# Two logarithms together, both exponentials together: reordering the last norm of a four-layer kernel's first stage

## Chip, cores and metric

One core of one Trainium2 chip runs the whole program in one launch. The metric is device time in microseconds; the time of a kernel is the median of several executions. A profile is one further execution, and its views (page, timeline, windows, waits) speak of that one.

## What is computed

The reference is four layers on a residual of 4 x 256 tokens by 256 channels. Each layer is an attention and a feed-forward block, and each block's input is "conditioned" by a bidirectional scan over a side tensor. Cut to what this case touches:

```
def cond(r, k, v, w, u, time_emb):            # side sums, one per block, eight in all
    nf, df = forward scans of (exp(k) * v, exp(k)); nb, db = the same backward
    num = nf + nb - exp(k) * v + exp(u + k) * v
    den = df + db - exp(k) + exp(u + k)
    return sigmoid(r) * num / max(den, 1e-8) * (0.8 + 0.2 * tf)
def attn0(x):                                  # linear attention with decay
    qkv = rmsnorm(x) @ ternary(qkv_w).T
    out = chunked scan over q, k, v
    return rmsnorm(rmsnorm(out)) @ ternary(proj_w).T
x = x + attn0(cond(x, side, side, w0, u0, temb))
x = x + ffn0(cond(x, side, side, w1, u1, temb))
...                                            # three more layers
```

## The kernel before

The program is written by hand, engine by engine: one function per stage and engine, each engine runs its instructions in the order in which they are written, and engines wait for one another by counters (`wait_ge`, `then_inc`). Activations lie as 128 channels by 1024 tokens, two such channel tiles; a "half" is 512 tokens, the width of one PSUM bank. There are eight stages, one per block. At the end of each the engines meet: TensorE, GpSimd, ScalarE and VectorE each signal their arrival (`arrive`), and none goes on to the next stage, SyncE with its loads included, before all four have (`leave`). Between the two, ScalarE computes the sigmoid of the new residual and VectorE multiplies it with the next block's factor.

The first stage (`linear_...`) is the first attention. Its main loop has 16 units and one more pass; `n` counts the passes. The result of a group of four units stands in bank 6, is scaled by 0.25 and copied to `m.o`. The last norm needs the sum over channels of the squares: TensorE multiplies squares by a weight matrix (`m.wsq`) into bank 2 (line 913, two matmuls, the second of them from the square of bank 6, kept in `m.qs[0]`). ScalarE makes the inverse root of that as exp(-0.5 ln(x)) (`norm_root`, lines 298 and 300), VectorE scales `m.o` with it (`linear_apply`, line 698), TensorE projects (`mm`, line 159, from `l_o` and `l_wp`, into banks 3 and 4), VectorE adds to the residual (line 332).

Beside this runs background work on the side sums of the next block, as generators that are stepped a few instructions at a time between the units. A job is one channel tile of one block: `wkv_vector` on VectorE (16 scans, then additions of forward and backward sums, lines 195 to 213, and the factor, line 226), `wkv_scalar` on ScalarE (an exponential, line 231, then the denominator's logarithm, line 237, and exp(-x) of it, line 243, so the inverse). There are fourteen jobs in all, two per block but the first; the first stage runs two of them, `wkv_db` being the denominator and `wkv_nb` the numerator. `run_out` runs what is left of a generator. Before the change ScalarE's third step of the last pass is the logarithm and inverse of the second job, so they stand ahead of the square of bank 6. Functions whose tables differ need a table load on ScalarE, which the compiler puts ahead of the instruction.

`keep_busy` issues matmuls of a matrix of ones into a bank that nobody reads.

## Time and profile before

| | |
|---|---|
| median of 3 executions | 1629.18 us (1627.47 to 1632.87) |
| the profiled execution | 1629.31 us, of which the span of the profile is 1628.1 us |
| busy, share of the span: TensorE | 1464.5 us (90%) |
| VectorE | 1202.9 us (74%) |
| ScalarE | 890.5 us (55%) |
| GpSimd | 371.1 us (23%) |
| mean granted TensorE clock | 0.965 of full |

The first stage ends at about 147 us, the fifth runs from about 676 to 1060 us. Timeline rows name an instruction by the line of the kernel, its operation, the tile that it writes and those that it reads (buffer numbers left out), with a count where neighbours are merged; an fp32 matmul leaves two records, so "x8" of such are four matmuls. In brackets stands the idle time ahead of the instruction and who ended it. PEclk is the granted clock of TensorE as a share of the full 2.4 GHz, 0.50 being 1.2 GHz. An instruction's listed end can lie some 0.08 us behind the start of the next, since neighbours on an engine overlap a little.

### The profile page before, as it was taken

How to read it: one execution, taken by the hardware profiler on the slowest of the kernel's cores; microseconds unless marked ns; L12 is line 12 of the kernel's file. 1: busy time of each engine (PE TensorE's matmuls, PEld its weight loads, DVE VectorE, ACT ScalarE, POOL GpSimd, SP SyncE). 2: the span in 40 equal slices, each digit the busy share in tenths (PEclk: the TensorE clock that was granted, in tenths of full speed). 3: DMA queues.
4: the chain of work that ended last, by engine and by line, in shares of the span. 5: the costliest groups of instructions: out<-in, count | busy, mean ns of one | idle time of the engine just before them, and what ended most of it. 6: DMA issues, size and time to landing. Idle time of an engine off the chain costs nothing.

```text
span 1628.1 us, 16550 instructions
## 1 busy us (share of the span) xinstructions
PE 1464.5 (90%) x5269; PEld 789.8 (49%) x5280; DVE 1202.9 (74%) x1962; ACT 890.5 (55%) x1604; POOL 371.1 (23%) x239
## 2 busy tenths in 40 slices
PE   5886999999899999988999999767888888999998
PEld 2444465577444444444555555333233333477776
DVE  8784686466476367588898988686999999656655
ACT  6454286456233123468787878476866534245443
POOL 1000432160100001000000000020489876023332
PEclk9996999999899999999999999887999999999999
DMA  4001793350400000221121212102000000111110
GB/s 136 1 1 42 266 328 129 81 108 1 155 0 0 0 16 1 73 61 56 27 74 24 77 21 83 48 1 85 0 1 0 1 1 0 55 44 45 55 44 27
DMA packets 45942, 88.18 MB, mean 54 GB/s; under 512 B 10208, under 2 KB 27552, under 8 KB 43552
## 3 DMA queue, kind: packets, MB, share of 16 engines
q1 hardware_dynamic: 40768, 61.42, 13.1%
q0 software_dynamic: 5088, 25.69, 4.5%
q8 instruction: 44, 0.72, 0.2%
q14 instruction: 42, 0.34, 0.1%
HBM read 70.44 MB, written 7.22 MB: 48 GB/s over the span
## 4 chain that ended last, share of the span: by engine, by line
PE 34%; DVE 9%; ACT 6%; issue 4%; POOL 4%; PEldq 1%; DMA 0%; POOLq 0%; DVEq 0%; SPq 0%; ACTq 0%; PEld 0%
PE bank L159 25%; PE bank L3282 3%; POOL s_bu L3177 3%; DVE s_bu L2997 2%; PE bank L2522 2%; PE bank L2498 1%; DVE s_bu L2992 1%; PE bank L3208 1%; DVE g_p L2169 1%; PE bank L2509 1%; DVE g_th L2188 1%; PEldq L147 1%; POOL q_t L2745 1%; DVE q_g L2727 0%; ACT g_p L2335 0%
## 5 line engine op out<-in xcount | busy, mean ns | idle before, releaser
L3177 POOL TENSOR_TENSOR s_bu<-s_rep,s_du 128x1024 f32<-128x1024 f32 x64 | 150.5, 2356 | 88.7 <-ACT s_rep L3045 52.7
L2992 DVE TENSOR_TENSOR_SCAN s_bu<-bank,s_bu 128x1024 f32<-128x1024 f32 x64 | 146.0, 2282 | 4.7 <-POOL s_bu L3177 2.7
L159 PE MATMUL bank<-e_xs,e_wsp 128*128 128x512 f32 x528 | 127.7, 391 | 0.7 <-issue 0.7
L3282 PE MATMUL bank<-s_bu,ident 128*128 128x512 f32 x256 | 123.1, 603 | 0.7 <-DVE s_dl L2949 0.2
L3061 ACT ACTIVATE bank<-s_dl,s_an 128x510 f32<-128x510 f32 x128 | 82.8, 683 | 53.1 <-DVE s_bu L2992 53.1
L2745 POOL TENSOR_TENSOR q_t<-q_t,q_g 128x704 f32<-128x704 f32 x8 | 13.7, 1718 | 429.0 <-ACT q_t L2790 429.0
L159 PEld LDWEIGHTS bank<-e_xs,e_wsp 128*128 128x128 f32 x528 | 99.0, 188 | 22.8 <-issue 1.9
L159 PE MATMUL bank<-r_am,r_b 128*128 128x512 f32 x240 | 106.0, 592 | 1.4 <-DVE r_am L1789 1.4
L1855 ACT ACTIVATE r_sl<-bank 128x512 f32<-128x512 f32 x28 | 16.7, 598 | 128.7 <-PE bank L159 128.6
L159 PE MATMUL bank<-conditioned,g_wqk 128*128 128x512 f32 x160 | 79.6, 623 | 8.0 <-ACT g_th L2360 7.8
L3392 DVE TENSOR_TENSOR e_s<-e_s,bank 128x512 f32<-128x512 f32 (+1 forms) x50 | 34.3, 686 | 68.8 <-ACT e_s L3524 68.7
L3524 ACT ACTIVATE e_s<-bank 128x512 f32<-128x512 f32 (+1 forms) x50 | 30.0, 599 | 96.1 <-PE bank L159 96.1
L2997 DVE TENSOR_TENSOR s_bu<-s_bu,bank 128x1024 f32<-128x1024 f32 x64 | 76.4, 1194 | 1.2 <-PE bank L3208 1.1
L159 PE MATMUL bank<-e_h,e_wdsp 128*128 128x512 f32 x264 | 75.6, 422 | 0.8 <-DVE e_h L3460 0.8
L159 PEld LDWEIGHTS bank<-r_am,r_b 128*128 128x128 f32 x240 | 45.5, 190 | 58.8 <-issue 56.4
L3282 PEld LDWEIGHTS bank<-s_bu,ident 128*128 128x128 f32 x256 | 49.1, 194 | 46.6 <-issue 39.1
L3535 POOL TENSOR_TENSOR e_wsp<-e_wgu,e_wsp 128x512 fp32r<-128x512 f32 x22 | 33.5, 1522 | 157.7 <-ACT e_wsp L3481 157.7
L1875 POOL TENSOR_TENSOR r_ys<-r_y,r_y 128x512 f32<-128x512 f32 x14 | 21.1, 1504 | 198.9 <-DVE r_y L1801 198.9
L2344 ACT ACTIVATE g_p<-g_p,g_st 128x128 f32<-128x128 f32 (+1 forms) x128 | 50.9, 446 | 24.4 <-DVE g_st L2179 24.1
L2335 ACT ACTIVATE g_p<-g_p,g_st 128x128 f32<-128x128 f32 (+1 forms) x128 | 56.5, 444 | 10.8 <-DVE g_st L2172 10.8
L159 PE MATMUL bank<-g_th,g_wo 128*128 128x512 f32 x128 | 59.5, 610 | 1.9 <-DVE g_th L2188 1.8
L3208 PE MATMUL bank<-s_bc,s_pick 96*128 96x512 bf16 x128 | 38.9, 386 | 24.0 <-DVE s_bu L2997 21.0
(529 smaller groups left out, 3521.4 us busy)
## 6 DMA issues: line engine op xcount, KB each, us to landing
g_turn<-g_q SPq DMA_DIRECT2D x64, 128.0 KB, 2.3
e_wgu<-in_e_gu SPq DMA_DIRECT2D x22, 256.0 KB, 2.7
b_vw<-b_values SPq DMA_DIRECT2D x48, 64.0 KB, 3.3
e_wd<-in_e_down SPq DMA_DIRECT2D x22, 128.0 KB, 2.7
r_w<-in_r_w SPq DMA_DIRECT2D x3, 896.0 KB, 8.2
g_wqk<-in_g_qk SPq DMA_DIRECT2D x4, 640.0 KB, 4.0
g_wgv<-in_g_gv SPq DMA_DIRECT2D x4, 640.0 KB, 3.8
g_wo<-in_g_wo SPq DMA_DIRECT2D x4, 512.0 KB, 3.5
```

Of the source, the lines that this page charges most:

```text
L159: last = e.matmul(out, lhs, rhs, start=start and n == 0, stop=stop and n == len(pairs) - 1, skip_group_check=True)
L2335: e.activation(s[:, cols], s[:, cols], ACT.Exp, bias=m.st[:, 0, c + i:c + i + 1], scale=m.SC, accum_out=m.st[:, 1, c + i:c + i + 1]).then_ ...
L2344: e.activation(s[:, cols], s[:, cols], ACT.Copy, scale=m.st[:, 2, c + i:c + i + 1]).then_inc(k["g_normal"].up(), 1)
L2522: e.matmul(grouped_mixed_bank(k, a, j > 0)[:, :], m.v[a % 2][:, tile(2 * b + j // 2)], m.pt[n % 2][:, :], start=j < 2, stop=j != 1, skip_g ...
L2992: e.tensor_tensor_scan(b, flat(k.pairs[n % 2][:, :, :]), b, 0.0, ALU.mult, ALU.add).then_inc(k["s_scanned"].up(), 1)
L2997: e.tensor_tensor(b, b, flat(k.pairs[2][:, :, :]), ALU.mult).then_inc(k["s_weighted"].up(), 1)
L3061: e.activation(banks[2 * (n % 2) + i][:, :].rearrange("p (b t) -> p b t", t=T)[:, :, 1:T], m.dl[:, et, half(h)].rearrange("p (b t) -> p b ...
L3177: e.tensor_tensor(m.bu[n % m.NBU][:, :, :], m.rep[:, 2 * np:2 * np + 2, :], m.du[:, et, half(h)].unsqueeze(1).to_broadcast([P, 2, HALF]), ...
L3208: last = e.matmul(banks[4 + i][:, :], m.pick3[:, x:x + 1].to_broadcast([6 * N, P]), m.bc3[:, half(h)], start=True, stop=True, skip_group_c ...
L3282: summed = e.matmul(banks[6][:, :], k.ident[:, :], m.bu[(n - 1) % m.NBU][:, i, :], start=np == 0 and i == 0, stop=np == m.NP - 1 and i == ...
L3392: e.tensor_tensor(s, s, k.banks[5 + 2 * (n % 2)][0:rows, :], ALU.mult).then_inc(k["e_product"].up(), 1)
L3535: e.tensor_tensor(m.wsp[q % 2][1][:, :, :, :], m.wgu[q % 4][:, :, :, :], m.wsp[q % 2][0][:, :, :, :], ALU.subtract).then_inc(k["e_weights_ ...
```

## The change

Five edits. In `linear_scalar` the last pass steps the background two times, so that the second job's logarithm and inverse are left over; the square of bank 6 and the copy now come first, then the norm's logarithm, the denominator's logarithm, the norm's exponential, the denominator's exponential. In `linear_vector` the scaling of `m.o` stands ahead of what is left of the background, which is the factor. In `linear_tensor` five matmuls of ones stand between the sums and the projection. In `wkv_vector`, for all fourteen jobs, the addition of the denominator trades places with that of the numerator, and the maximum with the product of the side terms.

```diff
--- before.py
+++ after.py
@@ -192,22 +192,22 @@
                 wkv_finish(k, e, jobs[at - 1])
                 yield
         e.wait_ge(k.v_steps.sem, scanned)
-        e.tensor_tensor(nb[:, :], nb[:, :], k.nf[:, :], ALU.add).then_inc(k.v_steps.sem, 1)
-        num = k.v_tick()
-        yield
         e.tensor_tensor(db[:, :], db[:, :], k.df[:, :], ALU.add).then_inc(k.v_steps.sem, 1)
         den = k.v_tick()
+        yield
+        e.tensor_tensor(nb[:, :], nb[:, :], k.nf[:, :], ALU.add).then_inc(k.v_steps.sem, 1)
+        k.v_tick()
         yield
         e.wait_ge(*k["wkv_euk"].at(j + 1))
         e.wait_ge(k.v_steps.sem, den)
         e.tensor_tensor(db[:, :], db[:, :], k.euk[:, :], ALU.add).then_inc(k.v_steps.sem, 1)
         den = k.v_tick()
         yield
+        e.wait_ge(k.v_steps.sem, den)
+        e.tensor_scalar(db[:, :], db[:, :], 1e-8, None, ALU.max).then_inc(k["wkv_den"].up(), 1)
+        yield
         e.tensor_tensor(k.euk[:, :], k.euk[:, :], k.kvg[:, ct, :], ALU.mult).then_inc(k.v_steps.sem, 1)
         own = k.v_tick()
-        yield
-        e.wait_ge(k.v_steps.sem, den)
-        e.tensor_scalar(db[:, :], db[:, :], 1e-8, None, ALU.max).then_inc(k["wkv_den"].up(), 1)
         yield
         e.wait_ge(k.v_steps.sem, own)
         e.tensor_tensor(nb[:, :], nb[:, :], k.euk[:, :], ALU.add).then_inc(k["wkv_num"].up(), 1)
@@ -680,8 +680,8 @@
             step(background, 3)
         if u == 2 and p < 3:
             linear_spread_vector(k, e, p + 1)
+    linear_apply(k, e, 1)
     run_out(background)
-    linear_apply(k, e, 1)
     arrive(k, e)
     for ct in range(CT):
         if ct == CT - 1:
@@ -780,13 +780,18 @@
             e.wait_ge(*k["l0_mixed"].at(n))
             e.mul(m.o[:, (p - 1) % 2, half((p - 1) // 2)], banks[6][:, :], 0.25).then_inc(k["l0_out"].up(), 1)
         if n:
-            step(background, 3)
-    run_out(background)
+            step(background, 3 if n < m.UNITS else 2)
     e.wait_ge(*k["l0_mixed"].at(m.UNITS))
     e.activation(m.qs[0][:, :], banks[6][:, :], ACT.Square, scale=0.25).then_inc(k["l0_squares"].up(), 1)
     e.wait_ge(*k["m0_cleared"].at(16))
     e.mul(m.o[:, 1, half(1)], banks[6][:, :], 0.25).then_inc(k["l0_out"].up(), 1)
-    norm_root(k, e, 1, 1, m.rs, 2.0 ** -23 * 1e-6, banks[2])
+    rs = m.rs[:, half(1)]
+    e.wait_ge(*k["square_sums"].at(4))
+    e.activation(rs, banks[2][:, :], ACT.Ln, scale=1.0 / C, bias=k.eps_col(2.0 ** -23 * 1e-6)).then_inc(k.a_steps.sem, 1)
+    wkv_log(k, e, 1)
+    e.wait_ge(k.a_steps.sem, k.a_tick())
+    e.activation(rs, rs, ACT.Exp, scale=-0.5).then_inc(k["inverse_root"].up(), 1)
+    wkv_invert(k, e, 1)
 
 
 
@@ -912,6 +917,7 @@
         e.wait_ge(*k["l0_squares"].at(c + 1))
         last = e.matmul(banks[2][:, :], m.wsq[:, c, :], a[:, :], start=c == 0, stop=c == CT - 1, skip_group_check=True)
     last.then_inc(k["square_sums"].up(), 1)
+    keep_busy(k, e, banks[7], 5)
     e.wait_ge(*k["normed"].at(4))
     for ct in range(CT):
         mm(e, banks[3 + ct][:, :], [(m.wp[:, c, tile(ct)], m.o[:, c, half(1)]) for c in range(CT)]).then_inc(k["l0_projected"].up(), 1)
```

ScalarE's instructions at the end of the first stage, before (`wkv_db_73` is the denominator, `l_rs` the norm's root, `l_q_90` the square of bank 6):

```order
L747 COPY l_v_97<-bank 128x8x16
L237 ACT_TABLE_LOAD
L237 ACTIVATE wkv_db_73<-wkv_db_73 128x1024
L243 ACT_TABLE_LOAD
L243 ACTIVATE wkv_db_73<-wkv_db_73 128x1024
L786 ACTIVATE l_q_90<-bank 128x512
L788 ACTIVATE l_o<-bank 128x512
L298 ACT_TABLE_LOAD
L298 ACTIVATE l_rs<-bank,eps 128x512
L300 ACT_TABLE_LOAD
L300 ACTIVATE l_rs<-l_rs 128x512
L275 ACT_TABLE_LOAD
```

and now:

```order
L747 COPY l_v_97<-bank 128x8x16
L785 ACTIVATE l_q_90<-bank 128x512
L787 ACTIVATE l_o<-bank 128x512
L790 ACT_TABLE_LOAD
L790 ACTIVATE l_rs<-bank,eps 128x512
L237 ACTIVATE wkv_db_73<-wkv_db_73 128x1024
L793 ACT_TABLE_LOAD
L793 ACTIVATE l_rs<-l_rs 128x512
L243 ACTIVATE wkv_db_73<-wkv_db_73 128x1024
L275 ACT_TABLE_LOAD
```

The square and the copy stand first, the two logarithms share a load and so do the two exponentials.

VectorE from the first residual of the last passes on, before (`wkv_nb_71` the numerator, `wkv_euk` the side terms, `factor_60` the next block's factor, `l_o` what is scaled for the projection):

```order
L332 TENSOR_TENSOR residual<-residual,bank 128x512
L195 TENSOR_TENSOR wkv_nb_71<-wkv_nb_71,wkv_nf 128x1024
L198 TENSOR_TENSOR wkv_db_73<-wkv_db_73,wkv_df 128x1024
L203 TENSOR_TENSOR wkv_db_73<-wkv_db_73,wkv_euk 128x1024
L332 TENSOR_TENSOR residual<-residual,bank 128x512
L206 TENSOR_TENSOR wkv_euk<-wkv_euk,side_gain 128x1024
L210 TENSOR_SCALAR wkv_db_73<-wkv_db_73 128x1024
L213 TENSOR_TENSOR wkv_nb_71<-wkv_nb_71,wkv_euk 128x1024
L226 TENSOR_TENSOR factor_60<-wkv_nb_71,wkv_db_73 128x1024
L698 SCALAR_TENSOR_TENSOR l_o<-l_o,l_w_85,l_rs 128x512 x2
L332 TENSOR_TENSOR residual<-residual,bank 128x512
```

and now:

```order
L332 TENSOR_TENSOR residual<-residual,bank 128x512
L195 TENSOR_TENSOR wkv_db_73<-wkv_db_73,wkv_df 128x1024
L198 TENSOR_TENSOR wkv_nb_71<-wkv_nb_71,wkv_nf 128x1024
L203 TENSOR_TENSOR wkv_db_73<-wkv_db_73,wkv_euk 128x1024
L332 TENSOR_TENSOR residual<-residual,bank 128x512
L207 TENSOR_SCALAR wkv_db_73<-wkv_db_73 128x1024
L209 TENSOR_TENSOR wkv_euk<-wkv_euk,side_gain 128x1024
L213 TENSOR_TENSOR wkv_nb_71<-wkv_nb_71,wkv_euk 128x1024
L698 SCALAR_TENSOR_TENSOR l_o<-l_o,l_w_85,l_rs 128x512 x2
L226 TENSOR_TENSOR factor_60<-wkv_nb_71,wkv_db_73 128x1024
L332 TENSOR_TENSOR residual<-residual,bank 128x512
```

Denominator and numerator additions have changed places, the maximum stands ahead of the product of the side terms, and the factor behind the scaling.

TensorE from the last unit on, before:

```order
L865 MATMUL bank<-l_sm_104,l_v_97 32x128 x8
L870 MATMUL bank<-l_ql_103,l_st_101 128x128
L913 MATMUL bank<-l_k_88,l_wsq 128x512
L913 MATMUL bank<-l_q_90,l_wsq 128x512
L159 MATMUL bank<-l_o,l_wp 128x512 x4
L926 MATMUL bank<-m_wr,conditioned 128x8 x16
```

and now:

```order
L870 MATMUL bank<-l_sm_104,l_v_97 32x128 x8
L875 MATMUL bank<-l_ql_103,l_st_101 128x128
L918 MATMUL bank<-l_k_88,l_wsq 128x512
L918 MATMUL bank<-l_q_90,l_wsq 128x512
L825 MATMUL bank<-ones 128x512 x5
L159 MATMUL bank<-l_o,l_wp 128x512 x4
L932 MATMUL bank<-m_wr,conditioned 128x8 x16
```

Five matmuls of ones stand between the sums and the projection.

## Rows read from the trace of the kernel before

**Rows 1.** Timeline, TensorE, stage's end: start, length, instruction, count [idle before, releaser].
```profile
125.30 0.49 PE L870 MATMUL bank<-l_ql,l_st 128*128 128x128 f32 x2
125.63 1.02 PE L913 MATMUL bank<-l_k,l_wsq 128*128 128x512 f32 x2
134.11 2.08 PE L913 MATMUL bank<-l_q,l_wsq 128*128 128x512 f32 x2 [7.46 <-ACT l_q L786]
140.35 6.07 PE L159 MATMUL bank<-l_o,l_wp 128*128 128x512 f32 x8 [4.17 <-DVE l_o L698]
146.68 1.92 PE L926 MATMUL bank<-m_wr,conditioned 128*128 128x8 f32 x16 [0.26 <-PEq L147]
149.62 3.58 PE L926 MATMUL bank<-m_wr,conditioned 128*128 128x8 f32 x16 [1.02 <-DVE conditioned L282]
```

**Rows 2.** Timeline, ScalarE, end of the first stage, same columns.
```profile
130.15 1.06 ACT L237 ACTIVATE wkv_db<-wkv_db 128x1024 f32<-128x1024 f32 x1 [9.23 <-DVE wkv_db L210]
...
132.51 1.06 ACT L243 ACTIVATE wkv_db<-wkv_db 128x1024 f32<-128x1024 f32 x1
133.48 0.58 ACT L786 ACTIVATE l_q<-bank 128x512 f32<-128x512 f32 x1
133.96 0.59 ACT L788 ACTIVATE l_o<-bank 128x512 f32<-128x512 f32 x1
134.56 1.28 ACT L298 ACT_TABLE_LOAD   x1
136.22 0.69 ACT L298 ACTIVATE l_rs<-bank,eps 128x512 f32<-128x512 f32 x1 [0.38 <-PE bank L913]
136.93 1.28 ACT L300 ACT_TABLE_LOAD   x1
138.22 0.63 ACT L300 ACTIVATE l_rs<-l_rs 128x512 f32<-128x512 f32 x1
```

**Rows 3.** Timeline, VectorE, end of the first stage, same columns.
```profile
124.09 1.22 DVE L195 TENSOR_TENSOR wkv_nb<-wkv_nb,wkv_nf 128x1024 f32<-128x1024 f32 x1
125.23 1.22 DVE L198 TENSOR_TENSOR wkv_db<-wkv_db,wkv_df 128x1024 f32<-128x1024 f32 x1
126.55 1.23 DVE L203 TENSOR_TENSOR wkv_db<-wkv_db,wkv_euk 128x1024 f32<-128x1024 f32 x1
...
129.43 0.68 DVE L210 TENSOR_SCALAR wkv_db<-wkv_db 128x1024 f32<-128x1024 f32 x1
...
133.60 1.23 DVE L226 TENSOR_TENSOR factor<-wkv_nb,wkv_db 128x1024 f32<-128x1024 f32 x1 [2.36 <-ACT wkv_db L243]
138.89 1.41 DVE L698 SCALAR_TENSOR_TENSOR l_o<-l_o,l_w,l_rs 128x512 f32<-128x512 f32 x2 [4.06 <-ACT l_rs L300]
```

**Rows 4.** Windows: length, busy per engine (count), PEclk, DMA share, GB/s.
```profile
36.00:38.00 2.00, 0.94 (x3) 0.49 (x4) 2.00 (x4) 0.00 (x0) 0.00 (x0) 1.00 0.00 0
128.00:130.00 2.00, 0.00 (x0) 0.00 (x0) 2.00 (x3) 0.00 (x0) 0.00 (x0) 1.00 0.00 0
132.00:134.00 2.00, 0.00 (x0) 0.00 (x0) 0.40 (x1) 1.99 (x4) 0.00 (x0) 0.50 0.00 0
148.00:150.00 2.00, 0.98 (x8) 0.89 (x7) 1.23 (x1) 0.24 (x1) 0.00 (x0) 0.64 0.92 280
```

**Rows 5.** Timeline, TensorE, early in the first stage.
```profile
31.95 3.68 PE L820 MATMUL bank<-ones 128*128 128x512 f32 x8
37.06 1.95 PE L159 MATMUL bank<-l_sq,l_wqkv 128*128 128x512 f32 x4 [1.43 <-DVE l_sq L306]
```

**Rows 6.** Timeline, SyncE's queue, the second stage's first load.
```profile
146.50 0.34 SPq L1037 DMA_DIRECT2D m_const<-in_m_const  x1
```

**Rows 7.** Source view of line 237, its waits: releaser, us, times.
```profile
  DVE wkv_db L210: 9.2, 1
```

**Rows 8.** Windows, the fifth stage as a whole.
```profile
676.00:1060.00 384.00, 353.65 (x1186) 188.44 (x1188) 327.17 (x793) 293.14 (x652) 0.00 (x0) 0.96 0.20 58
```

**Rows 9.** Chain that ended last: start, length, what.
```profile
810.46 1.22 DVE wkv_nb L195
```

## The prediction

> **What bounds the kernel now.** The question is not which engine is busiest over the whole run but what ends last at the end of the first stage, because everything of the second stage stands behind it. I read the timelines of that stretch engine by engine: TensorE first, to find where it stands still, then what it stood still for.
>
> TensorE finishes the last unit of the attention (line 870, into bank 6) at 125.30 + 0.49 = 125.79 us and the first of two matmuls of the norm's sums at 126.65; then it does nothing for 7.46 us, until the second one at 134.11, and again nothing for 4.17 us until the projection at 140.35 [rows 1]. What it waits for is on ScalarE. That engine is idle for 9.23 us, until 130.15, and what it waits for is the denominator of the side sums (line 210 on VectorE), not the attention [rows 2]. Only when the logarithm and the exponential of that denominator are done does it square bank 6, at 133.48, although bank 6 was ready at 125.79: 7.7 us of delay that is pure order of instructions. Behind the square the chain is copy, table load, logarithm, table load, exponential (ends at 138.85), then VectorE's scaling at 138.89 for 1.41 us [rows 3], then the projection, which ends at 140.35 + 6.07 = 146.42.
>
> The second thing to see is TensorE's clock. It is granted in full (2.4 GHz) at 128 to 130 us, and at half (1.2 GHz) at 132 to 134 [rows 4]; between the two TensorE had stood idle since 126.65. So the second sum matmul takes 2.08 us where the first took 1.02, and the projection 6.07 us [rows 1], where four matmuls of the same width, in one run at full clock, take 3.68 [rows 5].
>
> Who stands behind the projection? The last arrival at the meeting of the engines is TensorE's, so SyncE issues the second stage's loads at 146.50, 0.08 us after the projection [rows 6], and the second half's residual, sigmoid, product and router logits follow: those logits start at 149.62, 3.2 us after the projection [rows 1]. No transfer was started earlier on a clock of its own in this stretch, so the second stage should move as a block with the projection's end. The chain of waits does not reach back to here: in that view the walk back ends at a transfer of a later stage. The block argument therefore rests on the program's fences and on SyncE's issue time.
>
> **The change part by part.** I build the new end of the stage on the old time axis.
>
> *Square first.* The last logarithm leaves ScalarE's background work (two steps in place of three in the last pass), so nothing waits ahead of bank 6. Square from 125.83 for 0.58 us, to 126.4; the copy for 0.59, to 127.0; the table load for 1.28, to 128.3 [rows 2]. Nobody else waits for ScalarE meanwhile: its next users all stand in this same chain. TensorE's second sum matmul can start when the first ends, 126.65, and takes about the first one's 1.02 at full clock: 127.7. The table load, not the sums, is then the later one, by 0.6 us.
>
> *Logarithms together.* The norm's logarithm is 0.69 us: 128.3 to 129.0. Then comes a new wait: the logarithm of the denominator stands ahead of the norm's exponential, so that exponential, and behind it scaling and projection, now wait for the denominator. When is it ready? Before, it was at 129.43 + 0.68 = 130.11 [rows 3]. In VectorE's new order the product of the side terms stands behind it: 1.14 us less (the distance of two such instructions, 124.09 to 125.23). The two additions of the denominator no longer stand directly behind each other: 125.23 to 126.55 is 1.32 us, so 0.18 less. That gives 128.8, 0.2 us ahead of ScalarE. The logarithm runs 1.06 us, to 130.05; the one load for both exponentials 1.28, to 131.35; the norm's exponential 0.63, to 132.0 [rows 2]; the denominator's exponential, 1.06, follows beside VectorE.
>
> *Scaling ahead of the factor.* VectorE starts the scaling at 132.05 and ends at 133.45 (1.41). The factor, 1.23, moves behind it [rows 3], into the time in which TensorE projects. Its cover is the first half of the projection, 1.84 us; even with the product of the first half behind the first residual VectorE is free again at about 137.2, when the projection ends. If that cover were gone it would cost those 1.2 us.
>
> *Five matmuls of ones.* They fill TensorE from 127.7 for 5 x 0.92 = 4.6 us (3.68 / 4 [rows 5]) to 132.3, ahead of the projection's start at 133.5, and so cost nothing if the clock is full. They leave a pause of 1.2 us. A pause of 1.43 us after four such matmuls, at 37.06, kept the granted clock at 1.00 [rows 4, 5]. So I take the projection at full clock: 133.5 + 3.68 = 137.2. Against 146.42 this is **9.2 us** earlier.
>
> *The clock behind the projection.* At 148 to 150 us the mean granted clock is 0.64 [rows 4]: full for 28% of it, so it fell at about 148.6, 2.1 us after the projection's end. After 126.65 it stayed full for over 3.3 us. In the new run TensorE has been at full clock all along. The second half's sixteen logit matmuls took 3.58 us at half clock, the first half's 1.92 at full [rows 1]; they will run from 3.2 us after the projection. The bounds are 0 and 1.7 us of gain; nearest to neither, I take the middle, **0.8 us**.
>
> *The exchanged additions in all fourteen jobs of side sums.* The same busy time, but other neighbours. Where a maximum stands directly behind the addition that it reads, and the last addition directly behind its product, each costs 0.18 us by the distance above (1.32 against 1.14), and a pair of additions loses its 0.18. Outside the fifth stage I take it as hidden, since the maximum's only reader, ScalarE's logarithm, waited for it once only in the whole run, for the 9.2 us above [rows 7]. In the fifth stage VectorE is busy 327 of 384 us [rows 8], and the chain that ended last passes over the first of these additions [rows 9]. Three of its four jobs get two new stalls each, 3 x 0.36 = 1.1 us, and the pieces between other VectorE work change length by some 0.5 us either way. Bounds -0.5 to +2.5 us; I take **+0.5**, since TensorE is the one that is nearly full there (354 of 384 us).
>
> The Trainium skill, VectorE: DVE Perf Modes, section "The DRAIN you can't avoid", says that chaining instructions through a semaphore costs nothing beyond the pipeline flush that each has anyway. The 1.32 against 1.14 us of [rows 3] says 0.18, and the measurement decides. By the page the sum would be 0.5 us lower, and the denominator 0.18 later, still in time.
>
> The Trainium skill, ScalarE: Activation LUTs, section "Table sets: the hidden batching unit", says that one set holds both the logarithm and the exponential, so that ln then exp needs one load. By that rule grouping would be pointless and 1.28 us of the new path would fall out as well. The rows show a load ahead of each (134.56 and 136.93 [rows 2]), and the new order keeps one between the last logarithm and the first exponential, so I don't use it.
>
> *Sum.* The profiled execution took 1629.31 us (span 1628.1), practically the median of 1629.18. 1629.3 - 9.2 - 0.8 + 0.5 = **1619.8 us**. With the terms at their ends: 1629.3 - 9.2 - 1.7 - 0.5 = 1617.9 and 1629.3 - 9.2 + 2.5 = 1622.6.
>
> **The rivals.**
>
> *Projection at low clock.* The pause ahead of it lets the clock fall. With the 6.07 us of the old projection it ends 2.4 us later and the time is 1622.2; wholly at half clock, 4 x 2.08 = 8.3 us, it is 4.6 us more, 1624.4. Against it: the pause at 37.06. For it: that one is a single case, and 7.46 us was enough to fall.
>
> *The new wait holds.* The denominator is not earlier, 130.11 as before: its logarithm ends at 131.2 and everything behind is 1.15 us late, 1621.0; the pause ahead of the projection then grows to 2.3 us, and with the clock gone as well it is 1623.4. Against it stand the two terms of 1.14 and 0.18 us.
>
> *The gain is eaten later.* The additions' new order costs VectorE more than I think, in the fifth stage above all, or a later stage waits for something that does not move with the fence. Half of the 9.2 us lost gives 1624.9, all of it 1629. For it: the chain passes there. Against it: nothing in the next stage starts ahead of 146.42 but the loads done long before.
>
> *Slower: the five matmuls at half clock.* They stand in TensorE's queue ahead of the projection, which cannot overtake them. If the clock falls before 126.65 and stays, the second sum ends at 128.7, the five take 5 x 2.08 = 10.4 us to 139.1, and a projection of 8.3 us ends at 147.4: 1.0 us behind the old end, with the additions 1630.8. It decides where the five end behind the scaling: at about 1.0 us each they still fit (132.7), at 2.08 they don't. Against it: the full clock at 128 to 130 with TensorE idle [rows 4]; with more work in that stretch it should not be lower.
>
> *The change doesn't do what it says* would mean that square and sums still wait; in the new order nothing but the attention stands ahead of the square, and I give this no share of its own.
>
> **How the numbers follow.** Forecast 0.72 (1617.9 to 1622.6); low clock in the projection 0.10; the wait holds 0.05; eaten later 0.09; slower mechanism 0.04. The three runs shown span 1627.47 to 1632.87, so a median of a few runs can lie a us or so off: the range is 1616.8 to 1624.4, which takes in the forecast's bounds and most of the first two rivals. A measurement here can tell about 0.3%, 4.9 us, from no change: faster means below 1624.3. Faster: forecast, low clock, the wait, and a little of the third: 0.87. Within 0.3%: the rest of the third and most of the fourth: 0.11. Slower: 0.02.
>
> **What would show it.** ScalarE: square at about 126, logarithms at 128.3 and 129.0, one load, exponentials from 131.3, with no idle time between the logarithms (right) or a wait for the denominator (second rival). TensorE: sums ended at 127.7, five matmuls of ones for 4.6 us, projection of some 3.7 us from 133.5 (right), over 6 us (first rival) or straight behind the ones (slower). SyncE's first load of the second stage at about 137.3. The start of the fifth stage earlier by 9 to 11 us, and its length within some 2 us of the old: longer speaks for the third rival. The prediction is wrong as a whole if the projection ends before 138 and the kernel still gains less than 5 us.

## The result, and the profile after

| | before | after |
|---|---|---|
| median of 5 executions | 1629.19 us (1627.47 to 1636.95) | 1617.77 us (1614.88 to 1620.51) |
| ratio after / before | | 0.9918 (95%: 0.9889 to 0.9946) |
| the profiled execution | 1629.31 us | 1614.88 us |
| mean granted clock in it | 0.965 | 0.972 |

The kernel is faster, by less than 1%: by 11.4 us by the medians, by 13.4 us by the ratio (0.0082 x 1629.2), where 9.4 was forecast. The median lies 2.0 us under the forecast and inside the range; the time by the ratio, 1615.8, lies 1.0 us under the range's low end. So there was more gain than predicted, and the first question is where.

I cut both profiled executions at the same events and set the pieces side by side. The fourth and the fifth stage are cut at the third load that SyncE issues in them, 0.8 to 0.9 us behind the first; the last piece ends at the store of the result.

| piece (us) | before | after | difference |
|---|---|---|---|
| start to the end of the last unit's matmul | 125.79 | 124.96 | -0.8 |
| from there to the projection's end | 20.63 | 11.22 | **-9.4** |
| projection's end to the third stage's first load (second stage) | 150.03 | 147.00 | **-3.0** |
| third stage | 118.90 | 120.37 | +1.5 |
| fourth stage | 261.47 | 261.95 | +0.5 |
| fifth and sixth | 433.75 | 430.81 | **-2.9** |
| seventh and eighth | 511.51 | 511.46 | 0.0 |

First the piece that the change is about. TensorE at the end of the first stage, the timeline of the kernel after, with the same columns as [rows 1]:

```profile
124.47 0.49 PE L875 MATMUL bank<-l_ql,l_st 128*128 128x128 f32 x2
124.79 1.02 PE L918 MATMUL bank<-l_k,l_wsq 128*128 128x512 f32 x2
125.65 1.11 PE L918 MATMUL bank<-l_q,l_wsq 128*128 128x512 f32 x2
126.61 4.45 PE L825 MATMUL bank<-ones 128*128 128x512 f32 x10
132.48 3.70 PE L159 MATMUL bank<-l_o,l_wp 128*128 128x512 f32 x8 [1.42 <-DVE l_o L698]
136.47 1.92 PE L932 MATMUL bank<-m_wr,conditioned 128*128 128x8 f32 x16 [0.29 <-DVE conditioned L282]
139.39 2.16 PE L932 MATMUL bank<-m_wr,conditioned 128*128 128x8 f32 x16 [1.00 <-DVE conditioned L282]
...
145.95 10.54 PE L159 MATMUL bank<-conditioned,m_sg 128*128 128x512 f32 x24 [0.76 <-ACT m_xtok L1169]
```

The two idle times of [rows 1], 7.46 and 4.17 us, have become one of 1.42, and the projection takes 3.70 in place of 6.07. ScalarE in the same stretch, against [rows 2]:

```profile
124.99 0.60 ACT L785 ACTIVATE l_q<-bank 128x512 f32<-128x512 f32 x1 [6.21 <-PE bank L875]
125.49 0.59 ACT L787 ACTIVATE l_o<-bank 128x512 f32<-128x512 f32 x1
126.09 1.28 ACT L790 ACT_TABLE_LOAD   x1
127.39 0.69 ACT L790 ACTIVATE l_rs<-bank,eps 128x512 f32<-128x512 f32 x1
127.98 1.06 ACT L237 ACTIVATE wkv_db<-wkv_db 128x1024 f32<-128x1024 f32 x1
129.06 1.28 ACT L793 ACT_TABLE_LOAD   x1
130.35 0.63 ACT L793 ACTIVATE l_rs<-l_rs 128x512 f32<-128x512 f32 x1
130.88 1.04 ACT L243 ACTIVATE wkv_db<-wkv_db 128x1024 f32<-128x1024 f32 x1
```

From the square on ScalarE never waits: no row behind the first has brackets, and one load serves each pair. VectorE, against [rows 3]:

```profile
125.53 1.22 DVE L203 TENSOR_TENSOR wkv_db<-wkv_db,wkv_euk 128x1024 f32<-128x1024 f32 x1
126.67 0.68 DVE L332 TENSOR_TENSOR residual<-residual,bank 128x512 f32<-128x512 f32 x1
127.26 0.68 DVE L207 TENSOR_SCALAR wkv_db<-wkv_db 128x1024 f32<-128x1024 f32 x1
...
131.01 1.41 DVE L698 SCALAR_TENSOR_TENSOR l_o<-l_o,l_w,l_rs 128x512 f32<-128x512 f32 x2 [0.67 <-ACT l_rs L793]
132.34 1.22 DVE L226 TENSOR_TENSOR factor<-wkv_nb,wkv_db 128x1024 f32<-128x1024 f32 x1
```

The denominator is ready at 127.26 + 0.68 = 127.94, and its logarithm starts at 127.98: the new wait is met with 0.04 us to spare. SyncE's first load of the second stage, against [rows 6], follows 0.08 us behind the projection:

```profile
136.26 0.34 SPq L1043 DMA_DIRECT2D m_const<-in_m_const  x1
```

Second, TensorE's clock behind the projection. Windows of the kernel after (columns as in [rows 4]), then two of the kernel before:

```profile
140.00:142.00 2.00, 2.00 (x16) 2.00 (x16) 0.28 (x2) 0.00 (x0) 0.00 (x0) 0.75 0.96 381
142.00:144.00 2.00, 2.00 (x12) 2.00 (x11) 1.19 (x6) 1.61 (x5) 0.00 (x0) 0.50 0.17 70
144.00:146.00 2.00, 1.24 (x10) 1.13 (x9) 0.70 (x4) 1.97 (x6) 0.00 (x0) 0.90 0.00 0
```

```profile
150.00:160.00 10.00, 9.73 (x39) 8.44 (x39) 3.67 (x19) 4.80 (x10) 0.00 (x0) 0.50 0.25 100
162.00:163.00 1.00, 1.00 (x3) 0.43 (x2) 0.00 (x0) 0.00 (x0) 0.70 (x2) 0.89 0.00 0
```

Before, the clock fell some 2 us behind the projection and lay at half (1.2 GHz) until some 16 us behind it, though TensorE was busy 9.73 us of 10; after, it fell too, at about 141, but was back at full (2.4 GHz) before 146. The 24 records of the shared expert's first product, 10.54 us above, took 12.77 in the kernel before:

```profile
157.73 12.77 PE L159 MATMUL bank<-conditioned,m_sg 128*128 128x512 f32 x24 [0.27 <-ACT m_xtok L1163]
```

Third, the fifth stage. From its third load, that of the causal mask, to the end of its last output product it took 371.07 us before and 368.75 after, and most of that lies in the last product (line 159, `g_wo`), in the kernel before and after:

```profile
1039.06 8.83 PE L159 MATMUL bank<-g_th,g_wo 128*128 128x512 f32 x16 [1.83 <-DVE g_th L2188]
```

```profile
1027.12 7.13 PE L159 MATMUL bank<-g_th,g_wo 128*128 128x512 f32 x16 [1.83 <-DVE g_th L2194]
```

The same eight matmuls behind the same idle time of 1.83 us are 1.70 us shorter; the remaining 0.62 lies ahead of them. The windows around the end of this pause, before and after, show the clock:

```profile
1038.00:1039.00 1.00, 0.00 (x0) 0.00 (x0) 1.00 (x3) 0.50 (x1) 0.00 (x0) 1.00 0.00 0
1039.00:1040.00 1.00, 0.94 (x2) 0.58 (x3) 1.00 (x2) 0.00 (x0) 0.00 (x0) 0.73 0.00 0
```

```profile
1026.70:1030.70 4.00, 3.58 (x9) 1.67 (x10) 3.93 (x5) 0.00 (x0) 0.00 (x0) 1.00 0.00 0
```

Before, the granted clock is still full when the pause ends, and falls to half within the first microsecond of the product; after, it stays full. TensorE's rows over the 18.6 us ahead of the product are the same in both profiles to 0.02 us, so what TensorE did in that stretch doesn't tell the two apart.

### The profile page after: what moved, and what is told of

Read it like the earlier page. It is cut to its first block, busy times and chain, and to the rows that moved or that the text cites. A ratio compares the mean times of both kernels' runs of the same rounds, so it can differ in the third digit from the quotient of the medians.

```text
span 1613.6 us, 16568 instructions
## 1 busy us (share of the span) xinstructions
PE 1459.9 (90%) x5279; PEld 787.1 (49%) x5290; DVE 1202.7 (75%) x1962; ACT 888.2 (55%) x1602; POOL 372.1 (23%) x239
## 4 chain that ended last, share of the span: by engine, by line
PE 34%; DVE 9%; ACT 6%; issue 4%; POOL 4%; PEldq 0%; DMA 0%; POOLq 0%; DVEq 0%; SPq 0%; ACTq 0%; PEld 0%
PE bank L159 25%; PE bank L3288 3%; POOL s_bu L3183 3%; DVE s_bu L3003 2%; PE bank L2528 2%; PE bank L2504 1%; DVE s_bu L2998 1%; PE bank L3214 1%; DVE g_p L2175 1%; PE bank L2515 1%; DVE g_th L2194 1%; POOL q_t L2751 1%; ACT g_p L2341 0%; PE bank L2503 0%; PEldq L147 0%
## 5 line engine op out<-in xcount | busy, mean ns | idle before, releaser
L1800 DVE TENSOR_TENSOR r_sl<-r_sl,bank 128x512 f32<-128x512 f32 x28 | 19.0, 680 | 55.3 <-ACT r_sl L1861 55.3
```

## The experiments

Three questions were open: whether each edit earns what its step said, whether the 3.0 us behind the projection belong to the change, and what shortened the fifth stage. The kernel before, run beside each series, had medians of 1629.4 to 1631.5 us, so kernels of different series are compared by their ratios to it. "Stage end" is the time from the last unit's end to the projection's end (20.63 before, 11.22 after), "head" the time from there to the first product of the routed experts (35.76 and 32.77), and the fifth stage is taken as above. The edits are shown shortened, in places without slices, counters and yields.

| kernel | median us | ratio (95%) | stage end | head | fifth stage |
|---|---|---|---|---|---|
| after again | 1616.16 | 0.9913 (0.9897 to 0.9929) | 11.23 | 32.37 | 368.46 |
| before again | 1629.93 | 1.0012 (0.9994 to 1.0030) | 20.51 | 31.55 | 371.19 |
| after without the ones | 1622.43 | 0.9952 (0.9939 to 0.9965) | 13.72 | 35.81 | 368.69 |
| after with the old sums | 1620.27 | 0.9947 (0.9934 to 0.9960) | 14.26 | 31.84 | 371.08 |
| after, norm's pair first | 1621.29 | 0.9941 (0.9928 to 0.9953) | 10.47 | 39.16 | 370.56 |
| after, factor first | 1619.26 | 0.9944 (0.9924 to 0.9963) | 16.19 | 33.46 | 366.40 |
| before with the new sums | 1625.86 | 0.9979 (0.9961 to 0.9997) | 18.34 | 34.67 | 368.66 |
| before with the ones | 1629.54 | 1.0001 (0.9980 to 1.0021) | 19.65 | 33.26 | 371.18 |
| sums: maximum first only | 1618.21 | 0.9913 (0.9898 to 0.9928) | 11.42 | 34.66 | 368.89 |
| sums: denominator's addition only | 1622.30 | 0.9934 (0.9912 to 0.9956) | 14.06 | 35.81 | 370.99 |
| after, table loaded ahead | 1614.72 | 0.9902 (0.9885 to 0.9918) | 10.76 | 32.55 | 366.29 |
| after, one matmul of ones between the logits | 1615.62 | 0.9895 (0.9879 to 0.9911) | 11.23 | 33.09 | 368.03 |

**Both kernels once more**, unchanged: the kernel after,

> The changed kernel once more, to see how far the stages of two executions of one program lie apart. Theory (clock): the first stage up to the last unit, and the third to sixth stages, differ by up to 2 us each from the first profile, with another mean clock in the stretch that differs; the end of the first stage from the square to the projection is the same within 0.2 us. Rival (additions): all stages are the same within 0.3 us, so that differences between the kernels are the change's.

and the kernel before.

> The kernel before once more, for the spread of its stages between executions. Theory (clock): the stretch up to the last unit lies between 124.9 and 127.5 us as in the other profiles, the fifth and sixth stage together take either about 431 or about 433.5 us, and from the last unit to the projection's end it is 20.6 us within 0.3. Rival: the fifth and sixth stages are 433.75 us as in the first profile, and their 2 to 3 us are the change's.

The stage's end repeats to 0.1 us (11.23 and 20.51), and so does the last output product of the fifth stage: 7.13 again in the one, 8.83 again in the other. Those two differences belong to the change. The head does not repeat: the unchanged kernel before drew 31.55 us where it had drawn 35.76, with the first product of the shared expert at full clock this time:

```profile
154.83 10.54 PE L159 MATMUL bank<-conditioned,m_sg 128*128 128x512 f32 x24 [0.28 <-ACT m_xtok L1163]
```

One program spans 4.2 us there. The second stage as a whole came out nearly the same even so, 149.41 us where it had been 150.03: behind the shorter head 3.6 us were lost again, 1.97 of them where TensorE waits for a transfer of the tokens sorted by expert:

```profile
187.46 0.44 PE L1272 MATMUL bank<-ident,m_xst 128*128 128x128 f32 x2 [1.97 <-DMA m_xst<-m_sorted]
```

The kernel after repeats 146.60 for 147.00. So in both pairs the second stage is about 3 us shorter after the change, made up differently each time; two kernels of the table that differ from the kernel after in little, with the maximum first only and with the table loaded ahead, took 148.92 and 148.48. Whether those 3 us belong to the change stays open. The first piece is a draw as well: 124.96 and 127.46 us in the two profiles of the kernel after. A single pair of profiles is good only for the pieces that repeat.

**Without the ones.**

```diff
     last.then_inc(k["square_sums"].up(), 1)
-    keep_busy(k, e, banks[7], 5)
     e.wait_ge(*k["normed"].at(4))
```

> The changed kernel without the five matmuls of ones. Theory (clock): they buy the full clock for the projection and for the head of the second stage. Without them TensorE stands idle from about 126.8 to 132.4 us, the clock falls, the projection takes some 6 us in place of 3.7 (ends near 138.5), and the second stage, from the projection's end to the third stage's first load, takes about 150.0 us as before and not 147.0: together some 4.5 us above the changed kernel, about 1622 us. Rival (additions): the excess of the gain over the forecast comes from the new order of the side sums; then the second stage keeps its 147 us and only the projection's 2.4 us are lost, about 1620 us.

```profile
134.32 6.19 PE L159 MATMUL bank<-l_o,l_wp 128*128 128x512 f32 x8 [5.72 <-DVE l_o L698]
```

The projection starts 134.32 - 126.79 = 7.53 us behind the last unit, as with the ones (7.52), but behind an idle time of 5.72 it takes 6.19 us. The ones cost nothing on the path and are worth 2.5 us in the projection. In time this kernel is 6.3 us slower than the one after, beside it in its series (1621.0 to 1623.7 against 1612.1 to 1621.2), where 4.5 were expected. The head, 35.81, holds the rest in this profile. That the ones keep the clock up there as well would fit, but it isn't shown, since one profile of that piece is a draw.

**With the old order of the sums.** The other four edits stay; `wkv_vector` is that of the kernel before.

```diff
-        e.tensor_tensor(db, db, k.df, ALU.add)
         e.tensor_tensor(nb, nb, k.nf, ALU.add)
+        e.tensor_tensor(db, db, k.df, ALU.add)
         e.tensor_tensor(db, db, k.euk, ALU.add)
-        e.tensor_scalar(db, db, 1e-8, None, ALU.max)
         e.tensor_tensor(k.euk, k.euk, k.kvg, ALU.mult)
+        e.tensor_scalar(db, db, 1e-8, None, ALU.max)
```

> The changed kernel with the old order of the additions in all fourteen jobs. Theory (clock): the denominator is ready 1.3 us later (about 129.2 us), its logarithm, the load and both exponentials follow as much later, the projection starts near 133.8 instead of 132.5; the later stages keep their lengths within 1 us: about 1.3 us above the changed kernel, 1619 us, and up to 3 more where the longer pause lets the clock fall. Rival (additions): stages three to eight become longer by 2 to 4 us as well, since the new order is what makes them shorter: 1621 to 1623 us.

ScalarE now does wait for the denominator:

```profile
130.44 1.06 ACT L237 ACTIVATE wkv_db<-wkv_db 128x1024 f32<-128x1024 f32 x1 [1.24 <-DVE wkv_db L210]
```

The wait passes on to the projection (8.86 us behind the last unit in place of 7.52), whose pause grows to 2.76 us, and just behind its end the clock falls: 5.40 us. A wait of 1.24 us thus costs 3.0. The fifth stage is back at 371.08 with a last product of 8.83: it follows the order of the sums.

**Before, with the new sums alone.** The same lines the other way round in the kernel before.

> The kernel before with nothing but the new order of the additions in all fourteen jobs. Theory (clock): only the first stage's end feels it, since its last job's denominator is ready 1.3 us earlier and the whole chain hangs on it: from the last unit to the projection's end 19.3 us in place of 20.6; all later stages as before: about 1.3 us faster, 1628 us. Rival (additions): the later stages become shorter too, 3 to 5 us faster, 1625 us. Second rival (stalls, as the forecast had it): the fifth stage becomes 0.5 us longer.

The stage's end gains 2.2 to 2.3 us (18.34) where 1.3 was expected, as the projection also takes 5.12 us in place of 6.07; the fifth stage takes 368.66. The time falls by a ratio of 0.9979, 3.4 us: short of the 4.6 that those two make, within its interval. A net loss through stalls, my positive term, is refuted.

**The sums' two exchanges apart.** In the kernel after, only the maximum stands ahead of the product, the first two additions as before; then only the additions are exchanged.

```diff
-        e.tensor_tensor(db, db, k.df, ALU.add)
         e.tensor_tensor(nb, nb, k.nf, ALU.add)
+        e.tensor_tensor(db, db, k.df, ALU.add)
```

> The changed kernel with only the second exchange of the side sums (maximum ahead of the product), the additions of denominator and numerator in the old order. In seven profiles the fifth stage, from its first load to the end of its last output product, is 371.1 us with the old order of the side sums and 368.5 to 368.7 with the new. Theory (shorter middle pair): VectorE runs the side sums two by two between the attention's work, and the maximum (0.68 us) in place of the product (1.22) in the middle pair lets the softmax go on 0.5 us earlier: this exchange alone gives the 368.6. Rival (stall): it is the exchange of the two additions that gains, by parting the additions of the denominator: then 371 here. The first stage's end: denominator 0.2 us later than in the changed kernel, 11.4 us.

```diff
-        e.tensor_scalar(db, db, 1e-8, None, ALU.max)
         e.tensor_tensor(k.euk, k.euk, k.kvg, ALU.mult)
+        e.tensor_scalar(db, db, 1e-8, None, ALU.max)
```

> The changed kernel with only the first exchange (the denominator's addition ahead of the numerator's), the product ahead of the maximum as before. Theory (shorter middle pair): the fifth stage is 371 us as with the old order; the first stage's end is 1.1 us longer than in the changed kernel, 12.3 us, as the denominator comes that much later. Rival (stall): 368.6 here.

The last output product and the window at its pause, with the maximum first, then with the additions alone exchanged:

```profile
1030.49 7.13 PE L159 MATMUL bank<-g_th,g_wo 128*128 128x512 f32 x16 [1.83 <-DVE g_th L2194]
...
1030.00:1034.00 4.00, 3.50 (x8) 1.63 (x9) 3.93 (x4) 0.00 (x0) 0.00 (x0) 1.00 0.00 0
```

```profile
1032.60 8.83 PE L159 MATMUL bank<-g_th,g_wo 128*128 128x512 f32 x16 [1.83 <-DVE g_th L2194]
...
1031.50:1035.50 4.00, 2.90 (x4) 1.30 (x5) 3.93 (x5) 0.54 (x1) 0.00 (x0) 0.70 0.00 0
```

The maximum's place decides: 368.89 and a stage end of 11.42 with it first, 370.99 and 14.06 without. The exchanged additions are worth 0.2 us at the stage's end.

The fifth stage as a whole moves by more than that with the maximum first: 366.29 to 370.56 us in the table. All of this spread lies in its first 50 us, up to SyncE's second load of `g_wqk`, before and after:

```profile
726.90 0.58 SPq L2051 DMA_DIRECT2D g_wqk<-in_g_qk  x1
```

```profile
715.65 0.58 SPq L2057 DMA_DIRECT2D g_wqk<-in_g_qk  x1
```

From this load to the end of the last output product it is 318.6 to 318.8 us in all nine profiles with the maximum first, and 320.8 to 321.0 in all five with the product first. The maximum's place is worth 2.2 us there with either order of the additions, the additions 0.2.

**The factor ahead of the scaling**, as it stood before.

```diff
-    linear_apply(k, e, 1)
     run_out(background)
+    linear_apply(k, e, 1)
```

> The changed kernel with the factor of the side sums ahead of the scaling on VectorE, as before the change. Theory: the factor then waits for the denominator's exponential, the last of the two, so the scaling starts 2.1 us later behind the last unit and the projection 2.1 us later; the pause of TensorE ahead of it grows from 1.4 to 3.5 us, enough for the clock to fall in some executions: from the last unit to the projection's end 13.3 us at full clock, up to 15.7 at half, in place of 11.2. Time 2 to 5 us above the changed kernel, 1619 to 1622 us. Rival: VectorE is not on the path there (the factor fits beside), same time as the changed kernel, 1617 us.

```profile
134.06 1.22 DVE L226 TENSOR_TENSOR factor<-wkv_nb,wkv_db 128x1024 f32<-128x1024 f32 x1 [1.62 <-ACT wkv_db L243]
135.21 1.41 DVE L698 SCALAR_TENSOR_TENSOR l_o<-l_o,l_w,l_rs 128x512 f32<-128x512 f32 x2
```

The scaling waits for the denominator's exponential and then for the factor; the projection starts 2.1 us later, at 9.61 behind the last unit, behind a pause of 3.50, and takes 6.58 us at a lower clock. The delay was as expected, the clock came on top of it: 5.0 us in the stage's end.

**The norm's own pair first**, the denominator's logarithm behind the norm's exponential.

```diff
-    wkv_log(k, e, 1)
     e.wait_ge(k.a_steps.sem, k.a_tick())
     e.activation(rs, rs, ACT.Exp, scale=-0.5).then_inc(k["inverse_root"].up(), 1)
+    wkv_log(k, e, 1)
     wkv_invert(k, e, 1)
```

> The changed kernel with the square first, but the norm's logarithm and exponential both ahead of the denominator's, so one load more. Theory: the projection starts 0.7 us earlier (131.8), since VectorE is busy until 130.3 anyway; but the denominator's inverse comes 2.8 us later (134.7), the factor ends at 135.9 and holds the first residual and the product of the first half behind it on VectorE, so the second half's logits start some 2.0 us later (141.4 against 139.4): about 2 us slower than the changed kernel, 1620 us. Rival: what stands behind the projection has slack, then 0.7 us faster, 1617 us.

```profile
137.22 1.23 DVE L226 TENSOR_TENSOR factor<-wkv_nb,wkv_db 128x1024 f32<-128x1024 f32 x1 [3.12 <-ACT wkv_db L243]
```

The projection does start 0.75 us earlier (6.77 behind the last unit), but each of the four functions now has its own load, and the factor starts 137.22 - 127.38 = 9.84 us behind the last unit, where it had been 7.38. The second stage's first products come later for it:

```profile
141.10 6.97 PE L932 MATMUL bank<-m_wr,conditioned 128*128 128x8 f32 x32 [3.26 <-DVE conditioned L282]
```

They start 141.10 - 127.38 = 13.72 us behind the last unit, where it had been 136.47 - 124.96 = 11.51, so more is lost there than the projection wins. By the medians this kernel is 5.1 us slower than the one after, where 2 were expected; its head, 39.16, is the longest of all, and how much of that is the draw of that piece isn't shown. So standing together pays here by the factor, not by the projection.

**Before, with the ones alone.**

```diff
     last.then_inc(k["square_sums"].up(), 1)
+    keep_busy(k, e, banks[7], 5)
     e.wait_ge(*k["normed"].at(4))
```

> The kernel before with nothing but the five matmuls of ones ahead of the projection. This is the rival that ends slower, on its own ground: the clock is at half when the sums end at about 136.2 us. Wholly at half clock the five take 10.4 us and the projection 8.3, ends near 155: 8 us slower, 1638 us. Theory: the clock rises some 3 to 5 us after TensorE goes to work at 134.1, so about 2 of the five run at half clock, they end near 142.5, the projection at full clock near 146.2, where it ended before, and the second stage keeps the full clock at its head, 147 us in place of 150: about 3 us faster than before, 1627 us.

```profile
133.25 2.08 PE L913 MATMUL bank<-l_q,l_wsq 128*128 128x512 f32 x2 [7.45 <-ACT l_q L786]
135.11 6.03 PE L820 MATMUL bank<-ones 128*128 128x512 f32 x10
140.98 3.60 PE L159 MATMUL bank<-l_o,l_wp 128*128 128x512 f32 x8
```

No difference in time (1.0001). Behind the long wait the five take 6.03 us, at half clock (granted 0.50) until about 138.3 and at full from there, and hold the projection up: it starts 140.98 - 124.93 = 16.05 us behind the last unit, 1.5 later than before (140.35 - 125.79 = 14.56), and then takes 3.60 us, 2.5 less. The 1.0 us that is left does not show in the time, nor do the 3 us that were expected. This is the slower rival's mechanism in small, and not at its price: the clock was back by the end of the five. In the kernel after, with the square moved, the five run at full clock and hold up nothing.

**The table loaded ahead.** An exchange of work that might beat the kernel after: a logarithm of one column of ones while ScalarE idles ahead of the last square, so that its load lies in the idle time. On VectorE the maximum moves ahead of the second residual, so that the denominator comes earlier too.

```diff
+    e.wait_ge(*k["constants"].at(1))
+    e.activation(m.warm[:, :], k.ones[:, 0:1], ACT.Ln)
     e.wait_ge(*k["l0_mixed"].at(m.UNITS))
     e.activation(m.qs[0][:, :], banks[6][:, :], ACT.Square, scale=0.25).then_inc(k["l0_squares"].up(), 1)
...
         if n == 16:
+            step(background, 1)
             e.wait_ge(*k["l0_projected"].at(2))
...
-            step(background, 3)
+            step(background, 3 if n < 16 else 2)
```

> The changed kernel with a one-column logarithm put into ScalarE's idle time ahead of the last square, so that the table load of the two logarithms is done before it, and with the maximum ahead of the second residual on VectorE. Theory: the sums, ended at 1.8 us behind the last unit, then become the later one, the norm's logarithm starts 0.6 us earlier, and so does the denominator's: from the last unit to the projection's end 10.6 us in place of 11.2; 0.6 us faster than the changed kernel. Rival: the denominator or VectorE's last addition holds the chain, then 11.2.

```profile
121.44 1.28 ACT L787 ACT_TABLE_LOAD   x1
122.73 0.20 ACT L787 ACTIVATE l_warm<-ones 128x1 f32<-128x1 f32 x1
...
129.45 0.69 ACT L794 ACTIVATE l_rs<-bank,eps 128x512 f32<-128x512 f32 x1 [0.73 <-PE bank L922]
```

The load is off the path, and the norm's logarithm now waits 0.73 us for the sums: of 1.28 us, 0.46 are won (10.76 against 11.22). Its median, 1614.72, is the lowest of all, but 0.46 us is less than these timings can tell, and it can't be told from the kernel after (0.9902 against 0.9913 and 0.9918, intervals overlapping).

**One matmul of ones between the two halves of the logits**, against the clock's fall behind the projection.

```diff
         if tt % 4 == 0:
+            if l == 1 and tt:
+                keep_busy(k, e, k.banks[7], 1)
             conditioned(k, e, l, tt // 4)
```

> The changed kernel with one matmul of ones more in TensorE's pause of 1.0 us between the two halves' router logits. Theory: TensorE's clock falls some 5 us behind the projection because it has little to do there; with the pause filled it stays full through the second half's logits and the transposes: from the projection's end to the first expert product 31 us in place of 32.4 to 32.8; 1.5 us faster than the changed kernel. Rival: logits of eight columns and transposes do not hold the clock whatever stands between them: the same 32.5 us, or 0.1 more.

The head took 33.09 us, as in the kernel after (32.77 and 32.37), and the time cannot be told apart from it. Filling the pause between the halves changed nothing that shows: the granted clock was 0.50 from 143 to 146 us, with TensorE busy throughout.

## Why the prediction was right, and where it was wrong

**Square, logarithms, one load each: right.** Against the last unit's end, forecast and measured: square 0.04 and 0.03 us, norm's logarithm 2.5 and 2.43, denominator's 3.2 and 3.02, norm's exponential done 6.2 and 6.02, scaling 6.3 and 6.05, projection's start 7.7 and 7.52, its end 11.4 and 11.22. The stage's end gained 9.4 us where 9.2 was forecast, and the block behind it moved with SyncE's load as argued.

**The new wait: right, by less than I thought.** Forecast 0.2 us in hand, measured 0.04. The rival came about with the old sums, at nearly its price: the denominator 1.24 us late, part of the projection's clock gone as well, 3.0 us at the stage's end where the rival's second sum had 3.6 (1623.4 - 1619.8).

**Ones and projection: right.** 4.45 us for 4.6, a pause of 1.42 for 1.2, 3.70 us of projection for 3.68. The low-clock rival did not come about here; it did in three kernels with a later scaling, where the projection stood behind idle times of 2.56, 2.76 and 3.50 us and took 5.40, 5.40 and 6.58. Behind an idle time of 1.62 us, with the maximum first only, it took 3.70.

**The step that failed: "the exchanged additions in all fourteen jobs", taken at +0.5 us with bounds -0.5 to +2.5.** Measured: -2.3 us in the fifth stage between the two profiles, -2.7 between the two repeats, and -2.4 behind its first 50 us (318.60 against 320.99), outside the bounds. I counted stalls on VectorE. They are there: in the fifth stage the job's last pair, ahead of the residual's addition, grew. But the middle pair, which stands ahead of a step of the attention's weights (`g_p`), shrank, because a maximum of 0.69 us took the place of a product of 1.22. VectorE before and after:

```profile
816.07 1.22 DVE L203 TENSOR_TENSOR wkv_db<-wkv_db,wkv_euk 128x1024 f32<-128x1024 f32 x1
817.20 1.22 DVE L206 TENSOR_TENSOR wkv_euk<-wkv_euk,side_gain 128x1024 f32<-128x1024 f32 x1
818.34 0.28 DVE L2169 CUSTOM_DVE_ANT_0 g_p<-bank,g_msk 128x128 f32<-128x128 f32 x1
```

```profile
804.61 1.22 DVE L203 TENSOR_TENSOR wkv_db<-wkv_db,wkv_euk 128x1024 f32<-128x1024 f32 x1
805.86 0.69 DVE L207 TENSOR_SCALAR wkv_db<-wkv_db 128x1024 f32<-128x1024 f32 x1
806.47 0.28 DVE L2175 CUSTOM_DVE_ANT_0 g_p<-bank,g_msk 128x128 f32<-128x128 f32 x1
```

The pair takes 818.34 - 816.07 = 2.27 us before and 1.86 after. The stall is smaller than I took it, too: 805.86 - 804.61 = 1.25 us from start to start, against 1.13 of the independent pair on 817.20 - 816.07, so 0.12 us where I took 0.18. The Trainium skill, VectorE: DVE Perf Modes, section "The DRAIN you can't avoid", has such chaining cost nothing beyond the flush; the trace differs from it by that 0.12 us. Yet the larger part, 1.70 us, is the clock behind the last pause, which no count of VectorE's work would have given. That the place of the maximum does it is shown by the two kernels that split the sums; that the other 0.6 us come through this pair is argued, and how the maximum's place keeps the clock up is not shown.

So my rival "the gain is eaten later", which named this stage, had the wrong sign. Its half loss should also have read 1624.4 (1619.8 + 4.6), not 1624.9.

**The mis-sized step: "the clock behind the projection", 0.8 us with bounds 0 and 1.7.** Between the two profiles the piece behind the projection shrank by 3.0 us. I had followed the low clock only to the second half's logits; it reached on to the shared expert's first product (12.77 against 10.54). But the kernel before drew 31.55 us in the head when run again, less than either profile of the kernel after. So the size of this term in one profile is a draw. The second stage as a whole was 3.0 and 2.8 us shorter in the two pairs of profiles, and whether the change shifts it on average is open.

**The sum.** 9.4 + 2.4 us of repeatable gain from 1629.2 gives 1617.4, beside the median of 1617.8. That this is so close is partly luck: by the ratio the gain is 13.4 us, and 14.2 in the repeat, so 1.6 to 2.4 us are not placed. In the two profiles the second stage's 3.0 us stand against 1.5 lost in the third. The forecast's 1619.8 has the sums' term with the wrong sign, and 0.8 us for the clock behind the projection that no run pins to the change.

Open: the third stage took 118.9 us in ten profiles and 120.4 to 121.9 in four, of which two are the kernel after. The second stage behind its head was 3.6 and 3.7 us longer in the repeat of before and with the ones alone, and 1.7 with the table loaded ahead, than in the others; in the first two TensorE waits for the sorted tokens (1.97 and 2.11 us), and why they came late isn't shown.

## What to carry to other kernels

Where two chains use the same pair of functions on an engine that loads a table for each, run them as one, and move what stands ahead of the earlier chain behind it; then check by how much the newly joined input arrives in time: here it came 0.04 us early, and in the kernel where it came 1.24 us late the stage's end lost 3.0. Don't cost a reorder of background work by the job's sum of stalls alone: what stands ahead of the waiting work moved the other way here. And fill a pause ahead of a TensorE product only where the filler ends before the product could have started; where it ended later, with the ones alone, no time was won.

## What was not expected of the hardware

The clock behind one pause follows the program. Behind the fifth stage's last pause of 1.83 us it fell in all five profiles with the side terms' product ahead of the maximum (TensorE's product behind the pause took 8.83 us each time), and in none of the nine with the maximum first (7.13 each time), though the pause is the same.

The clock behind a stage's end does not follow the program alone. The kernel before took 35.76 us and 31.55 us for the same head; in the slower one TensorE was busy 9.73 of 10 us at half clock.

Each switch between logarithm and exponential loads a table here: with the norm's pair first, ScalarE shows four loads of 1.28 us in a row of four functions (at 128.52, 130.52, 132.46 and 134.83). The Trainium skill, ScalarE: Activation LUTs, section "Table sets: the hidden batching unit", has one load serve ln and then exp; the trace does not agree. In the kernel after, the two logarithms share the load at 126.09 and the two exponentials the one at 129.06.
